# The last tile's normalization and difference on another engine, other banks and order at the ends of a gated cross-attention block

### Which function is being tuned?

```python
# x: (4, 2048, 512), ctx: (4, 154, 512), 16 heads of 32, float32
x = x + tanh(g_xattn) * attention(layernorm(x), ctx, Wq, Wk, Wv, Wo)
h = layernorm(x)
h_prev = concatenate([zeros, h[:, :-1]], axis=1)          # the token before
xr = mu_r * h + (1 - mu_r) * h_prev
xk = mu_k * h + (1 - mu_k) * h_prev
r = sigmoid(xr @ W_r.T)
x = x + tanh(g_ffn) * r * (square(relu(xk @ W_k.T)) @ W_v.T)
```

### What was edited?

The change has four parts. (1) In each boundary the last tile is normalized by VectorE (subtract mean, times rstd) and no longer by ScalarE with a bias from GpSimd; its difference of tokens is made by VectorE too. Its transpose stands ahead of the v product of tile 3 and not inside it, the maxima of round 4 stand behind that product, and all their reductions behind the mixing. (2) The order of loads is context, Wk, x, Wq, Wv; the values of batch 0 are made between the first maxima. (3) In step 0 the seven later keys and values are made one at a time, one in each place between scores, tails and values, where there were up to two. (4) In block 15 and behind it, products are written to the scores' banks: r and v products have banks of their own, r products stand ahead of all v products, the v product of tile 3 of block 14 is made beside the last transposes, and VectorE makes the last output tile. `keys_or_values(u)` makes product u of the list `KV`. The diff, cut to its core:

```diff
+        K_END = g_bank + s_bank[0:2]
+        R_END = s_bank[2:4] + g_bank
+        V_END = s_bank
+        V3_END = s_bank[2]
...
-        early = ((Wk, buf1, buf1_loaded), (Wv, buf2, buf2_loaded), (Wq, WqT, WqT_loaded))
+        early = ((Wk, buf1, buf1_loaded), (Wq, WqT, WqT_loaded), (Wv, buf2, buf2_loaded))
...
-        TILES, FIRST_TILE, FIRST_UNIT = (2, 3), (0, 2), (0, G + 2)
-        KV_UNITS = 2 * G + 5
-        LATER_STORES = (48, 48, 48, 96)
...
+        KV = [(0, "k", g) for g in range(G)] + [(0, "v", m) for m in range(2)] + [
+            (1, "k", 0), (1, "k", 1), (1, "v", 0), (1, "k", 2), (1, "v", 1), (1, "k", 3), (1, "v", 2)]
+        KV_UNITS, FIRST_LATER = len(KV), G + 2
+        LATER_STORES = [16 * (B - 1) if kind == "k" else 16 for _, kind, _ in KV[G + 2:]]
+        kv_bank = s_bank[0:3] + s_bank[0:1] + [o_bank, d_bank] + [g_bank[n % 2] for n in range(7)]
...
+            load_ctx(0)
             for u in range(C):
                 load_weight(u, early_loaded[u])
-            load_ctx(0)
+            for t in range(TT):
+                load_xa(0, t)
             for u in range(C, 2 * C):
                 load_weight(u, early_loaded[u])
             for col, g in enumerate((g_xattn, g_ffn)):
...
-            for t in range(TT):
-                load_xa(0, t)
+            store_first_keys()
...
+                    store_first_values()
+                    for u in range(EARLY_UNITS + 2 * C, EARLY_UNITS + 3 * C):
+                        load_weight(u, late_loaded[u // C - 3])
...
+                last = which == 1 and t == TT - 1
...
+                if last:
+                    return
...
-                for t in range(1, TT):
+                for t in range(1, TT - 1):
...
                         act.wait_ge(later_stored[n], LATER_STORES[n])
                 for t in range(TT):
-                    norm2(i, t, pre)
-                    if pre and t == TT - 1:
-                        q_high(i + 1, 3, True)
+                    if t < TT - 1:
+                        norm2(i, t, pre)
                     x2_copy(i, t)
                 if pre:
-                    q_copy(i + 1, 3, True)
+                    q_split(i + 1, 3, True)
                 for c in range(C):
                     xk_high(i, c)
...
+            def norm2_last(i):
+                t = TT - 1
+                dve.wait_ge(rstd_ready[1], i * TT + t + 1)
+                dve.wait_ge(x2_done, i * TT + t - 1)
+                nc.vector.tensor_scalar(xn2[t % 2], x1[:, t, :], mv[:, 1, t, 0:1], rstd[:, 1, t:t + 1],
+                                        ALU.subtract, ALU.mult).then_inc(xn2_last, 1)
+
+            def difference_last(i):
+                dve.wait_ge(diff_ready, (i + 1) * (TT - 1))
+                dve.wait_ge(x2_ready, (i + 1) * TT)
+                nc.vector.tensor_tensor(diff[:, :, N - P:N], x2[:, :, N - P + 1:N + 1], x2[:, :, N - P:N],
+                                        ALU.subtract).then_inc(diff_last, 1)
...
-                reduce_max(i, 4, (2, 3))
+                reduce_max(i, 4)
                 if ffn:
                     mix_r(i - 1, 0)
+                else:
+                    kv_low_part(G + 1)
                 reduce_max(i, 5)
...
-                if pre:
-                    reduce_max(i + 1, 4, (0, 1))
+                norm2_last(i)
+                difference_last(i)
                 mix_k(i, 0)
-                if pre and ffn:
-                    gated(i - 1, TT - 1)
                 mix_k(i, 1)
                 xk_low(i, 0)
+                if ffn:
+                    gated(i - 1, TT - 1, V_BANK[TT - 1] if pre else V3_END)
+                xk_low(i, 1)
                 mix_k(i, 2)
-                xk_low(i, 1)
                 mix_k(i, 3)
                 xk_low(i, 2)
...
+            dve.wait_ge(x1_kept, 16 * BLOCKS)
+            dve.wait_ge(u_ready, BLOCKS * TT + 1)
+            nc.vector.tensor_tensor(kept, th[1], kept, ALU.add).then_inc(out_last, 1)
...
+                        if e == 0 and c == 1 and queries:
+                            pe.wait_ge(u_ready, i * TT + 1)
...
                 head_scores(i, 0)
                 if ffn:
                     ffn_k(i - 1, (3,))
+                else:
+                    keys_or_values(FIRST_LATER)
                 tail_scores(i, 0)
                 if ffn:
                     ffn_r(i - 1, 0)
+                else:
+                    keys_or_values(FIRST_LATER + 1)
                 values(i, 0, pre)
 
...
-                    def beside(c):
-                        if c == 1:
-                            x2_transposed(i, 3)
-                        elif c == 2:
-                            maxima(i + 1, 4)
-
+                    x2_transposed(i, 3)
                     if ffn:
-                        ffn_v(i - 1, 3, pre, beside)
-                    else:
-                        beside(1)
-                        beside(2)
-                else:
-                    ffn_v(i - 1, 3, pre)
-                    for t in range(TT):
+                        ffn_v(i - 1, 3)
+                    maxima(i + 1, 4)
+                else:
+                    ffn_r(i - 1, 3)
+                    for t in range(3):
                         project(i, t, pre)
-                    for t in range(TT):
-                        x2_transposed(i, t)
+                    x2_transposed(i, 0)
+                    project(i, 3, pre)
+                    x2_transposed(i, 1)
+                    v_product(i - 1, 3, V3_END, lambda c: x2_transposed(i, c) if c >= 2 else None)
 
             step(0, False, True)
             with pe.Fori(1, BLOCKS - 1) as i:
                 step(i, True, True)
             step(BLOCKS - 1, True, False)
             pe.wait_ge(x1_ready, BLOCKS * TT)
+
             ffn_k(BLOCKS - 1, (0, 1), queries=False)
-            ffn_k(BLOCKS - 1, (2,))
-            ffn_k(BLOCKS - 1, (3,))
-            for t in (0, 1):
-                ffn_r(BLOCKS - 1, t)
-            for t in (0, 1):
-                ffn_v(BLOCKS - 1, t, False)
-            for t in (2, 3):
-                ffn_r(BLOCKS - 1, t)
-            for t in (2, 3):
-                ffn_v(BLOCKS - 1, t, False)
+            for c in (2, 3):
+                ffn_k(BLOCKS - 1, (c,), queries=False, bank=K_END)
+            for t in range(TT):
+                if t == 0:
+                    pe.wait_ge(u_ready, (BLOCKS - 1) * TT + 1)
+                elif t >= 2:
+                    wait_relu(pe, BLOCKS - 1, t - 2)
+                r_product(BLOCKS - 1, t, R_END[t])
+            for t in range(TT):
+                if t < 2:
+                    wait_relu(pe, BLOCKS - 1, t + 2)
+                else:
+                    pe.wait_ge(th_ready, (BLOCKS - 1) * TT + t - 1)
+                v_product(BLOCKS - 1, t, V_END[t])
```

More of the change, by code:

```diff
@@ L139, in flamingo_block @@
         k_stored, v_stored = sem("k_stored"), sem("v_stored")
-        later_stored = [sem(f"later_stored{n}") for n in range(C)]
+        later_stored = [sem(f"later_stored{n}") for n in range(7)]
         k_loaded, v_loaded = sem("k_loaded"), sem("v_loaded")
@@ L344, in step @@
                 else:
+                    store_first_values()
+                    for u in range(EARLY_UNITS + 2 * C, EARLY_UNITS + 3 * C):
+                        load_weight(u, late_loaded[u // C - 3])
+                    sp.wait_ge(v_stored, 32)
+                    load_values(0)
+                    for u in range(EARLY_UNITS + 3 * C, ALL_UNITS):
+                        load_weight(u, late_loaded[u // C - 3])
                     for t in range(TT):
                         load_x1(i, t)
-                    for n in range(G + 3):
+                    for n in range(7):
                         store_later(n)
-                    for n in range(G):
+                    for n in range(7):
                         sp.wait_ge(later_stored[n], LATER_STORES[n])
@@ L366, in _ @@
             step(BLOCKS - 1, True, False)
-            for t in range(TT):
+            for t in range(TT - 1):
                 store_out(BLOCKS - 1, t)
+            sp.wait_ge(out_last, 1)
+            sp.dma_start(out_tiles[BLOCKS - 1, TT - 1], kept).then_inc(out_stored[TT - 1], 16)
             for t in range(TT):
@@ L536, in ctx_high, with kv_high @@
                     high(ctx_parts[item][:, HI, :, tokens], ctx_loaded_at[item][:, :, tokens], ctx_hi)
-            def key_high(item, g):
-                u = FIRST_UNIT[item] + g
+            def kv_high(u):
+                item, kind, n = KV[u]
                 act.wait_ge(kv_done, u + 1)
[L541 to L548, removed]
+                if item == 1 and kind == "k" and n >= 2:
+                    act.wait_ge(later_stored[n - 2], 48)
+                elif (item, kind, n) == (1, "v", 0):
                     act.wait_ge(v_stored, 32)
-                if item == m == 0:
+                if (item, kind, n) == (0, "v", 0):
                     act.wait_ge(mask_ready, 1)
```

(140 more changed lines are left out.)

178 lines of the change are left out of this document (89 added, 89 removed).

### What did one profiled run look like?

One profiled execution on the slowest core, in us unless ns is written; L12 is line 12 of the kernel. 1 busy time (PEld: TensorE's weight loads), 2 busy tenths in 40 slices (PEclk: granted clock), 3 DMA queues, 4 the chain that ended last, 5 costly groups with the idle time before them and its releaser, 6 DMA issues.

```text
span 1473.1 us, 27869 instructions
## 1 busy us (share of the span) xinstructions
PE 1370.6 (93%) x9436; PEld 998.9 (68%) x9436; DVE 1025.2 (70%) x1890; ACT 789.1 (54%) x1440; POOL 592.5 (40%) x807
## 2 busy tenths in 40 slices
PE   4779899999999999999999999999999999999977
PEld 4456676676767677676767767676776677677655
DVE  5666767767676777768677676867677686767642
ACT  4464655637465563746456374645637364664621
POOL 2113434344343434445353353435344352534333
PEclk9789999999999999999999999999999999999989
DMA  6521121102112120211212011121201112120000
GB/s 191 202 65 29 44 72 51 55 23 71 42 50 71 50 62 16 71 42 57 64 50 65 30 54 42 57 64 50 71 30 54 36 57 64 50 71 22 30 29 29
DMA packets 98795, 84.07 MB, mean 57 GB/s; under 512 B 49488, under 2 KB 63824, under 8 KB 98768
## 3 DMA queue, kind: packets, MB, share of 16 engines
q1 hardware_dynamic: 98768, 83.72, 18.6%
HBM read 58.79 MB, written 20.71 MB: 54 GB/s over the span
## 4 chain that ended last, share of the span: by engine, by line
PE 81%; DVE 8%; ACT 6%; issue 3%; POOL 1%; DMA 1%; SPq 0%; ACTq 0%; POOLq 0%; DVEq 0%
PE g_bank L1033 46%; PE g_bank L1189 10%; PE o_bank L1143 6%; PE s_bank L1117 4%; PE d_bank L1149 4%; PE s_bank L1093 3%; PE s_bank L1127 2%; ACT s_bank L626 2%; ACT pq L625 2%; PE d_bank L1039 2%; ACT buf L518 2%; PE o_bank L1039 1%; PE s_bank L1039 1%; DVE mm L841 1%; PE s_bank L1121 1%
## 5 line engine op out<-in xcount | busy, mean ns | idle before, releaser
L841 DVE TENSOR_REDUCE mm<-s_bank 128x3 f32<-128x462 f32 (+1 forms) x384 | 200.4, 579 | 180.1 <-PE s_bank L1093 180.1
L845 DVE TENSOR_TENSOR pq<-s_bank,pq 128x512 f16<-128x512 f32 x320 | 220.1, 689 | 67.9 <-ACT s_bank L626 67.3
L625 ACT ACTIVATE pq<-s_bank 128x512 f16<-128x512 f32 x320 | 191.8, 599 | 91.6 <-PE s_bank L1121 91.6
L1189 PE MATMUL g_bank<-buf,WkT 128*128 128x512 f32 x768 | 203.7, 416 | 38.5 <-DVE buf L758 38.5
L1033 PE MATMUL g_bank<-xnT,WqT 128*128 128x512 f32 x768 | 198.8, 405 | 3.7 <-DVE xnT L829 3.7
L1189 PEld LDWEIGHTS g_bank<-buf,WkT 128*128 128x128 f32 x768 | 144.5, 197 | 84.5 <-DVE buf L758 40.5
L1033 PE MATMUL g_bank<-WvT,buf 128*128 128x512 f32 x768 | 196.8, 400 | 2.2 <-POOL buf L446 2.2
L626 ACT ACTIVATE s_bank<-s_bank 128x512 f32<-128x512 f32 x320 | 194.1, 607 | 0.0
L1033 PE MATMUL g_bank<-WoT,buf 128*128 128x512 f32 x768 | 193.0, 401 | 0.0
L1033 PE MATMUL g_bank<-WrT,buf 128*128 128x512 f32 x768 | 189.5, 396 | 2.3 <-DVE place L867 2.3
L450 POOL TENSOR_TENSOR buf<-place,buf 128x512 fp32r<-128x512 f32 x64 | 82.7, 1293 | 243.7 <-ACT buf L518 243.7
(11 more groups left out here) (123 smaller groups left out, 2080.7 us busy)
## 6 DMA issues: line engine op xcount, KB each, us to landing
xa<-in_x SPq DMA_DIRECT2D x64, 256.0 KB, 3.6
x<-in_x SPq DMA_DIRECT2D x64, 256.0 KB, 2.7
out<-x SPq DMA_DIRECT2D x48, 256.0 KB, 2.0
k_all<-k_scratch SPq DMA_DIRECT2D x16, 256.0 KB, 2.9
k_low<-k_scratch SPq DMA_DIRECT2D x16, 256.0 KB, 2.9
v_main<-v_scratch SPq DMA_DIRECT2D x16, 256.0 KB, 2.7
place<-x SPq DMA_DIRECT2D x16, 256.0 KB, 2.4
out<-place SPq DMA_DIRECT2D x16, 256.0 KB, 2.1
```

Of the source, the lines that this page charges most:

```text
L625: nc.scalar.activation(pq[:, n, HI, :], bank[:, :], ACT.Exp, scale=SCALE).then_inc(p_hi, 1)
L841: nc.vector.reduce_max(maxima, scores, AX.X).then_inc(reduced, 1)
L845: nc.vector.tensor_tensor(pq[:, n, LO, :], score_bank[5 * g + n][:, :], pq[:, n, HI, :], ALU.subtract).then_inc(p_lo, 1)
L1189: ins = nc.tensor.matmul(K_BANK[c][:, :], WkT2[:, s, e, cols(c)], buf3[:, m, e, :], start=(e, n) == (0, 0), stop=(e, n) == (C - 1, len(PRO ...
```

### How long did it take before?

| | |
|---|---|
| time, median of 3 runs | 1475.84 us (1475.83 to 1477.14) |
| profiled execution | 1474.82 us, its span 1473.1 us |
| TensorE busy | 1370.6 us (93%) |
| VectorE busy | 1025.2 us (70%) |
| ScalarE busy | 789.1 us (54%) |
| GpSimd busy | 592.5 us (40%) |
| TensorE busy in 0 to 60 us, granted clock | 35.35 us, 0.87 |
| the same in 60 to 160 us | 80.98 us, 0.84 |
| the same in 160 to 250 us | 87.10 us, 1.00 |
| the same in 1400 to 1474 us | 55.31 us, 0.89 |

### Faster or slower?

Faster: a run takes 3.5% less time than it did.

| | before | changed |
|---|---|---|
| time, median | 1475.84 us (1471.57 to 1477.14) | 1422.57 us (1422.24 to 1423.38) |
| span of the profiled execution | 1473.1 us | 1421.7 us |
| start to the transpose of block 0's maxima | 57.1 us | 56.4 us |
| from there to that of block 1 (step 0) | 105.2 us | 86.9 us |
| from there to that of block 15 (14 blocks) | 1195.4 us | 1171.9 us |

The ratio is 0.9645, 95% interval 0.9625 to 0.9665: the kernel is faster by 53 us. The stages of the table save 0.7, 18.3, 23.5 and 8.9 us of the span.

What follows compares the result with a forecast made beforehand. The prediction took TensorE to bound the kernel, with its waits as what can be gained. From 1475.8 us it subtracted 21 (loop), 12 (start) and 9 (end) for 1433.8, predicted as 1434 us, range 1423 to 1449.

Steps and rivals of the forecast that it cites:

- 1.5 us kept per boundary, times 14: 21 us.: Loop: of about 2.2 us saved at each block boundary some comes back; 1.5 us kept, 21 us over 14 boundaries.
- The transpose ahead of the v product: Loop boundary: putting the last tile's transpose ahead of the v product helps the k products start about 2.2 us earlier.
- Saves two hand-overs.: Loop boundary: the change saves two hand-overs, part of the k products' start about 2.2 us earlier.
- K products about 2.2 us earlier.: Loop boundary: transpose moved ahead, reductions behind the mixing and two hand-overs saved start k products about 2.2 us earlier.
- The strongest slower way, VectorE as what every boundary waits for: Boundaries: VectorE's added work costs 2.7 us against 2.2 saved, ends give nothing: 1483 us; chance of slower 0.04.
- Start: 12 us.: Prologue and step 0: removing the 4.7 us and most of the 4.4 us wait, with smaller stalls and clock, gains 12 us.
- End: 9 us, 5 and 4.: Behind block 15: r products with own banks moving forward gain 5 us, the shorter last boundary 4 us; 9 us together.

### Why was the prediction right, with one term too small?

The forecast was 1434 us, faster, range 1423 to 1449; measured were 1422.57 us against 1475.84, 0.4 us under the low end of the range. The main cause of the gain is that TensorE waits less, mostly for VectorE, at every boundary between blocks and in step 0: its idle time fell by 36.5 us, from 102.5 to 66.0. The other 14.9 us are busy time of the same 9436 matmuls, which ran at a higher granted clock. By span the 51.4 us are 19.1 from the 14 boundaries, 4.4 from clock moments in the loop (short falls of the granted clock to half), 19.0 from the start with step 0, and 8.9 from the end.

- **"1.5 us kept per boundary, times 14: 21 us."** Right in size: the period of a block fell from 85.06 to 83.70 us, 1.36 us, 19.1 us in all. That reductions stood in the way in the middle of the chain was right too. With the last round of maxima and two of its reductions put back there, and nothing else, the period went from 83.70 to 85.96 us: the difference, now on VectorE, queued behind reductions that waited 2.56 us for their maxima. With normalization and difference on ScalarE and GpSimd, as before, the whole order is worth less, 1.12 us (85.37 to 84.25). The sum of the parts is not exact: with engines and order both put back the period was 85.37 and not 85.06 us, so other edits in the loop cost some 0.3 us, and which was not tried.
- **"The transpose ahead of the v product" helps.** No gain shown: with the transpose put back inside the product beside maxima and reductions the period was 85.93 us, with maxima and reductions alone 85.96. It was not put back by itself.
- **"Saves two hand-overs."** Small and conditional. With only normalization and difference back on ScalarE and GpSimd the period was 84.25 us: the moves are worth 0.55 us a block. With the old order they cost 0.56 us (85.37 with ScalarE and GpSimd, 85.93 with VectorE). VectorE's normalization took 1.25 us where ScalarE's took 0.81; by the traces it still ended a little earlier, as it needs no bias from GpSimd, and TensorE waited 0.45 us for it and not 0.69. VectorE's difference took 0.69 us, GpSimd's 1.04.
- **"K products about 2.2 us earlier."** Behind the last transpose they came 1.35 us earlier (4.98 to 3.63 us). TensorE's idle time right ahead of them fell by 1.81 us, from 2.21 to 0.40. New waits of 0.45 us for the normalization and 0.17 us for the second low part took some of that back, and a wait of 0.68 us for the first values product of the attention shrank to 0.50: together 1.37 us.
- **The loop's clock was left out.** Before, three blocks of the loop took 1.45 us more each, with a granted clock of 0.98 over the block and 1.54 us more busy time for the same 580 matmuls; changed, none did. This 4.4 us is no fixed price: with maxima and reductions alone put back 11 blocks had it, with the transpose put back too 5, with engines and order both back none, though a block was 1.7 us longer than changed. The prediction put no term on it.
- **The strongest slower way, VectorE as what every boundary waits for.** It cost less than the change saved: VectorE is still what each boundary waits for, but by 0.45, 0.40 and 0.17 us. The run with the order alone put back (maxima, reductions and transpose) came nearer to it: it was faster than the kernel before by only 12 us, although start and end kept their gains.
- **"Start: 12 us."** This is the step that was mis-sized; it measured 19.0. The wait of 4.7 us for the first values is gone, and that of 4.4 us for the tail scores in step 0 shrank to 1.9. But the prologue, where x and Wq come ahead of Wv, gave only 0.7 us by the first transpose of the maxima: new waits of 6.9 and 4.4 us came ahead of the first queries, which still began 4.3 us earlier (35.35 to 31.07), and then 6 us of values' products stood behind them. Its idle time fell by 2.2 us, and its busy time rose by 1.5 at a lower granted clock (0.89 to 0.85). Step 0 (the work of block 0, with the later keys and values between its attention products) gave 18.3 us. Of these, 7.6 are idle time and 10.7 are busy time of the same 551 matmuls, as the granted clock rose from 0.83 to 0.98. The prediction added up waits and put no price on the clock they bring down; it had the granted clocks of 0.84 and 0.87 before it, and named the clock without a price. With the seven later keys and values back in pairs (up to two products in one place), keys first, step 0 took 13.7 us more and the kernel 1435.09 us; with keys and values in turn, still in pairs, 9.0 us more. So the pairs cost 9.0, and keys first 4.7 more; that the 4.7 are the third key's wait for the first key's store is read from a wait of 5.6 us that the trace shows in one case and not in the other. Normalization, difference and order at the boundary behind step 0 account for 2.6 us more (89.4 with all of them back, 86.9 changed); the last 2 us were not isolated.
- **"End: 9 us, 5 and 4."** The sum was right, 8.9, but by luck; the parts were not. From the first k product behind block 15 to the end it was 47.3 and then 39.6 us, 7.7 less, and 1.2 ahead of it. With the old banks and order behind block 15 it took 42.5 us, so these gave 2.9 and not 5. The other 4.8 us are, by the traces, 2.5 in the chain to the first square's low part, 1.6 in a stretch of 72 products that took 16.6 and not 18.2 us, and 0.6 behind the last product, where VectorE makes the last output tile. None of these three was tried alone. The changed kernel also lost clock here. The run with only the later keys in pairs has the same code behind step 0; its end took 104.2 us and not 106.6, with a granted clock of 1.00 and not 0.96 ahead of the first k product. Measured against it, banks and order are worth 3.7 us and the end 11.3.

In the clock moments TensorE's granted clock reads 0.50 (1.2 GHz), and in the blocks of the loop without one 1.00 (2.4 GHz). In step 0 it was 0.83 on average with 19.0 us of idle time in 105, and 0.98 with 11.4 in 87. The Trainium skill, "TensorE: Matmul & The Clock Gate", section "What's actually happening", says the gate is set by how busy the engine has been and that the slow state is the default. Step 0 agrees.

### What carries over to other kernels?

Look in an in-order engine's queue for work that nobody waits for yet and that stands ahead of, or inside, the chain that TensorE waits for: moving such reductions was worth 1.12 to 2.23 us a block, moving the chain's own work to a nearer engine 0.55, and that second move only paid once the queue was clear. Where TensorE's granted clock in a stretch is below full, a removed wait can bring back busy time as well: in step 0 7.6 us less idle time came with 10.7 us less busy time. It need not: in the prologue of the same kernel 2.2 us less idle time came with 1.5 us more busy time. Spread extra products one to a place (9.0 us here), and alternate those that share a staging tile (4.7 us).

### What did the runs show of the hardware?

VectorE's normalization of 128x512 took 1.254 us in all 16 blocks, from SBUF to SBUF, where its relu of the same size took 0.68 us from PSUM. In the boundary where it began at 213.39 us, GpSimd had begun a difference of its own 0.07 us earlier (two of them in a row, 2.22 us where the kernel before has 2.05):

```profile
213.32 2.22 POOL L459 TENSOR_TENSOR place<-x 128x512 f32<-128x512 f32 x2
```

The Trainium skill, "SBUF — State Buffer", section "Who interferes with whom", says that VectorE in a two-port mode and GpSimd share one pair of ports, and that whoever comes first keeps it for a whole instruction. The numbers fit: a single such difference takes 1.04 us, so the first would end at about 214.36, and the normalization ended at 214.64. No run here has the two apart, so it stays a reading.

The moments of half clock were not tied to idle time alone. One of them, in the kernel before, behind a wait of 2.21 us that ended at 409.90:

```profile
410.00:411.00 1.00, 1.00 (x3) 0.81 (x4) 1.00 (x2) 0.33 (x1) 0.00 (x0) 0.50 0.00 0
```

With 2.39 to 2.44 us of idle time ahead of the k products, 5 and 11 of the loop's 14 blocks had one, with 2.2 us (before) 3, with 1.69 us or less none. In block 15 the changed kernel waits 2.52 us for VectorE ahead of a values product, and the clock behind it reads 0.50 from 1357 to 1358 us; the run with only the later keys in pairs has the same code and the same 2.52 us there, and its clock stays at 1.00. Executions of the kernel before went from 1471.1 to 1478.2 us, about as far apart as a few such moments are worth; that they are the reason was not shown.
